# Small products in 32-row tiles, evacuation on ScalarE, residual added by an accumulating transfer, x loads moved in the queue

**Profiler page.** How to read it: one execution, slowest core, us unless ns; L and a number is a source line. 1 busy time by engine, 2 the same in 40 slices (tenths; PEclk the granted TensorE clock), 3 DMA queues, 4 the chain that set the end, 5 groups by cost and what they waited for, 6 DMA issues and landing times.

```text
span 1515.1 us, 28782 instructions
## 1 busy us (share of the span) xinstructions
PE 1455.5 (96%) x11468; PEld 625.1 (41%) x11468; DVE 1358.7 (90%) x1268; ACT 1049.6 (69%) x1586; POOL 376.1 (25%) x359
## 2 busy tenths in 40 slices
PE   5879888999999999999999999999999999999998
PEld 2323334444444444444444444444444444444443
DVE  4999999999998999999998999989999899999930
ACT  6767567676787767776777767777678775656533
POOL 5000603216131330505122070411503133050010
PEclk9989999999999999999999999999999999999999
DMA  7456455675777668675778667776677665756468
GB/s 264 140 181 189 122 174 181 198 232 169 249 220 229 191 195 252 208 230 167 220 224 253 181 201 216 226 217 210 185 233 227 222 197 176 219 162 205 138 180 264
DMA packets 226869, 308.60 MB, mean 204 GB/s; under 512 B 17200, under 2 KB 169136, under 8 KB 226736
## 3 DMA queue, kind: packets, MB, share of 16 engines
q1 hardware_dynamic: 225184, 305.22, 65.6%
q0 software_dynamic: 1552, 1.55, 0.4%
HBM read 190.28 MB, written 38.14 MB: 151 GB/s over the span
## 4 chain that ended last, share of the span: by engine, by line
PE 80%; DVE 16%; issue 1%; DMA 1%; ACT 1%; POOL 0%; SPq 0%; DVEq 0%; ACTq 0%; POOLq 0%
PE z L409 40%; PE dc L449 22%; PE dw L482 14%; DVE nb L800 3%; PE z L482 3%; DVE nb L820 2%; DVE nb L822 2%; DVE nb L817 2%; DVE xv L807 1%; DVE nb L826 1%; DVE nb L824 1%; DVE yr L844 1%; DVE nb L808 1%; PE sm L532 1%; DMA yr<-in_planes 1%
## 5 line engine op out<-in xcount | busy, mean ns | idle before, releaser
L409 PE MATMUL z<-xv,wos 128*64 128x384 f32 x4608 | 762.2, 487 | 6.8 <-DMA xv<-in_x 6.8
L409 PEld LDWEIGHTS z<-xv,wos 128*64 128x64 f32 x4608 | 327.3, 136 | 425.2 <-issue 417.6
L449 PE MATMUL dc<-sr,wds 128*32 128x384 f32 x2304 | 403.9, 496 | 30.9 <-DVE yr L844 29.9
L449 PE MATMUL dc<-sh,wds 128*32 128x384 f32 x2304 | 403.5, 496 | 0.0
L800 DVE COPY_PREDICATED nb<-mu,xv 128x2280 f32<-128x2280 uint16 x96 | 268.8, 2800 | 13.9 <-ACT mu L622 13.8
L615 ACT ACTIVATE du<-z,ob 128x768 f32<-128x768 f32 x96 | 86.5, 901 | 232.5 <-PE z L409 229.4
L449 PEld LDWEIGHTS dc<-sr,wds 128*32 128x32 f32 x2304 | 136.1, 110 | 259.6 <-issue 258.9
L482 PE MATMUL dw<-yr,wy 128*64 128x388 f32 x616 | 229.6, 494 | 0.0
L482 PE MATMUL dw<-yh,wy 128*64 128x388 f32 x616 | 229.6, 494 | 0.0
L636 ACT ACTIVATE nb<-xv 128x2292 f32<-128x2292 f32 x96 | 202.6, 2111 | 11.0 <-DVE sr L833 9.7
L615 ACT ACTIVATE dv<-z,ob 128x768 f32<-128x768 f32 x96 | 86.4, 900 | 125.0 <-PE z L409 125.0
(11 more groups left out here) (122 smaller groups left out, 1599.5 us busy)
## 6 DMA issues: line engine op xcount, KB each, us to landing
xv<-in_x SPq DMA_DIRECT2D x272, 384.0 KB, 4.6
yr<-in_xr SPq DMA_DIRECT2D x96, 392.0 KB, 6.5
out<-ot SPq DMA_DIRECT2D x96, 388.0 KB, 6.1
yh<-yr SPq DMA_DIRECT2D x178, 196.0 KB, 5.7
st<-in_planes SPq DMA_DIRECT2D x56, 576.0 KB, 7.8
sh<-sr SPq DMA_DIRECT2D x160, 194.0 KB, 2.8
sh<-sr SPq DMA_DIRECT2D x32, 145.5 KB, 2.5
yr<-in_planes SPq DMA_DIRECT2D x8, 576.0 KB, 10.0
```

What stands on the lines that cost most here:

```text
L409: last = nc.tensor.matmul(acc[m], weights[:, kx, :], view[:, :, kx:kx + W], start=kx == 0, stop=kx == 2)
L449: last = nc.tensor.matmul(dc[m, q, 0:NB * PAIRS], weights[:, kx, q], view[:, :, cols], start=first, stop=final)
```

**Old kernel.**

| what | before |
|---|---|
| time, median of 3 | 1517.85 us (1517.3 to 1518.15) |
| profiled execution: time, span | 1516.9 us, 1515.1 us |
| busy: TensorE, VectorE, ScalarE, GpSimd | 96%, 90%, 69%, 25% |
| mean granted TensorE clock | 0.991 |
| hardware queue's share of 16 DMA engines | 65.6% |
| TensorE busy, 200 to 250 us | 44.23 of 50 us |
| TensorE busy, 450 to 700 us | 250 of 250 us |
| TensorE busy, 1440 to 1515 us | 70 of 75 us |
| chain of waits: TensorE, VectorE | 80%, 16% |
| evacuation of dc on VectorE (192 of them), mean of one | 613 ns |
| a step in the middle without small products (667.41 to 681.95 us) | 14.54 us |

**Computes.**

```python
x = x + L0(_gn(x))     # x: (8, 32, 192, 192) f32; _gn: 16 groups of 2 channels
x = x + L1(_gn(x))
# L0: off = 2*(sigmoid(conv3x3(x, w_off) + b_off) - 0.5): one (dx, dy) for each pixel and channel,
#     bilinear sampling at (pixel - off), reflected at the borders, then conv3x3(sampled, w_dcn) + b_dcn
# L1: pooled = mean over the image; hdn = relu(pooled @ w1 + b1);
#     kernels = (hdn @ w2 + b2): a 3x3 depthwise kernel for each channel of each image
```

**Patch.**

- SyncE no longer loads the residual. ScalarE evacuates dc with the bias into yr (and sums it); GpSimd then issues a transfer that adds the residual from memory onto yr. The square waits for that transfer.
- The sums of y are now those without the residual, so the mean of x is put back where the mean of y is used (`my`, `xdev`, `pooled_x`, with one more product in `hidden`, over w1x).
- All small products run in tiles of 32 rows of the output (quarters), where they had 128 or 64.
- SyncE issues the load of x for chunk i+2 ahead of the shift of the sampled rows of chunk i-1.

```diff
 
-            def residual(n):
-                b, j = divmod(n, CHUNKS)
-                k = y_at(n)
-                wait(sp, dw_mm, Q * (n - YS + 1))
-                if n >= YS:
-                    sp.wait_ge(y_sh[(n - YS) % HS], ring(n - YS, HS, h_dmas))
-                sp.dma_start(yr[:, k:k + NB], xr[b, j]).then_inc(r_in[n % YS], 16)
-
             def s_shift(n):
...
                         y_shift(n)
+                if i + 2 < TOTAL:
+                    x_load(i + 2)
                 if i:
                     s_shift(i - 1)
-                if i + 2 < TOTAL:
-                    x_load(i + 2)
-                if 0 <= i - DCN_STEP:
-                    residual(i - DCN_STEP)
                 if b + 1 < B and o < STILES:
...
             y_shift(TAIL + 2)
-            residual(LAST - 2)
             store(TAIL - 1)
-            residual(LAST - 1)
             y_shift(TAIL + 3)
...
             s_shift(LAST)
-            residual(LAST)
             for n in range(TAIL + 4, TOTAL - CHUNKS):
...
             halves = (slice(0, 2 * C), slice(2 * C, P))
+            quarters = [slice(C * g, C * g + C) for g in range(G)]
 
...
                 small_turn(what, b)
-                nc.tensor.matmul(sm[:, col:col + src.shape[1]], kc[:, K_AVG], src, start=True, stop=True)\
-                    .then_inc(small, 1)
+                for m in quarters:
+                    last = nc.tensor.matmul(sm[m, col:col + src.shape[1]], kc[:, K_AVG][:, m], src, start=True, stop=True)
+                last.then_inc(small, 1)
 
...
                 for i in range(2):
-                    for m in halves:
-                        nc.tensor.matmul(sm[m, C_OB + i:C_OB + i + 1], wo_sum[:, i], mean, start=True, stop=True)
+                    for g, m in enumerate(quarters):
+                        half = slice(C * (g % 2), C * (g % 2) + C)
+                        nc.tensor.matmul(sm[m, C_OB + i:C_OB + i + 1], wo_sum[:, i, half], mean, start=True, stop=True)
                 for q in range(Q):
-                    for g in range(G):
-                        last = nc.tensor.matmul(sm[C * g:C * g + C, C_DB + q:C_DB + q + 1], wd_sum[:, q], mean,
+                    for m in quarters:
+                        last = nc.tensor.matmul(sm[m, C_DB + q:C_DB + q + 1], wd_sum[:, q], mean,
                                                 start=True, stop=True)
...
             def hidden(b):
-                pe.wait_ge(y_step, Y_STEPS * b + 7)
+                pe.wait_ge(y_step, Y_STEPS * b + 8)
                 if b == 0:
...
                 small_turn("hid", b)
-                for q in range(Q):
-                    last = nc.tensor.matmul(sm[:, C_HID:C_HID + 1], w1r[:, q], pooled[:, q:q + 1],
-                                            start=q == 0, stop=q == Q - 1)
+                for m in quarters:
+                    for q in range(Q):
+                        nc.tensor.matmul(sm[m, C_HID:C_HID + 1], w1r[:, q, m], pooled[:, q:q + 1],
+                                         start=q == 0, stop=False)
+                    last = nc.tensor.matmul(sm[m, C_HID:C_HID + 1], w1xr[:, m], pooled_x[:], start=False, stop=True)
                 last.then_inc(small, 1)
...
                 for t in range(TAPS // 2):
-                    last = nc.tensor.matmul(sm[:, C_TAP + t:C_TAP + TAPS:TAPS // 2], w2r[:, t, :], hid[:],
-                                            start=True, stop=True)
+                    for m in quarters:
+                        last = nc.tensor.matmul(sm[m, C_TAP + t:C_TAP + TAPS:TAPS // 2], w2r[:, t, m], hid[:],
+                                                start=True, stop=True)
                 last.then_inc(small, 1)
...
 
+            def evacuate(n):
+                b, j = divmod(n, CHUNKS)
+                k = y_at(n)
+                wait(act, dw_mm, Q * (n - YS + 1))
+                if n >= YS:
+                    act.wait_ge(y_sh[(n - YS) % HS], ring(n - YS, HS, h_dmas))
+                for q in range(Q):
+                    act.wait_ge(dcn_mm, Q * n + q + 1)
+                    nc.scalar.activation(yr[:, k:k + NB, q, 1:PAIRS + 1],
+                                         dc[:, q, 0:NB * PAIRS].rearrange("p (k w) -> p k w", w=PAIRS),
+                                         ACT.Identity, bias=db[b % 2][:, q:q + 1],
+                                         accum_out=ys1[b % 2][:, q, j:j + 1]).then_inc(y_done, 1)
+
             def y_square(n):
...
                 k = y_at(n)
-                act.wait_ge(y_done, Q * (n + 1))
+                act.wait_ge(r_in[n % YS], ring(n, YS, r_dmas))
                 wait(act, y_sq, n)
...
                 c, e = i - DW_STEP, i - DCN_STEP - 1
+                if e >= 0:
+                    evacuate(e)
                 if b + 1 < B and 1 < o <= STILES + 1:
...
                     wait(act, o_done, Q * CHUNKS * (b - 1))
-                    read("wb", b - 1, wb[:], sm[:, C_WB:C_WB + Q], bias=mvy[:, 0:1])
+                    read("wb", b - 1, wb[:], sm[:, C_WB:C_WB + Q], bias=my[:])
                     act.wait_ge(small_rd, SMALL["wb", b - 1] + 1)
...
 
+            evacuate(LAST - 3)
+            finish_both(TAIL)
             y_square(LAST - 3)
-            finish_both(TAIL)
+            evacuate(LAST - 2)
+            finish_both(TAIL + 1)
             y_square(LAST - 2)
-            finish_both(TAIL + 1)
             finish_both(TAIL + 2)
+            evacuate(LAST - 1)
+            evacuate(LAST)
             y_square(LAST - 1)
...
             act.wait_ge(o_done, Q * CHUNKS * (B - 1))
-            read("wb", B - 1, wb[:], sm[:, C_WB:C_WB + Q], bias=mvy[:, 0:1])
+            read("wb", B - 1, wb[:], sm[:, C_WB:C_WB + Q], bias=my[:])
             act.wait_ge(small_rd, SMALL["wb", B - 1] + 1)
...
 
-            def evacuate(n):
-                b, j = divmod(n, CHUNKS)
-                k = y_at(n)
-                dve.wait_ge(r_in[n % YS], ring(n, YS, r_dmas))
-                if j == 0:
-                    dve.wait_ge(small_rd, SMALL["ob", b] + 1)
-                for q in range(Q):
-                    y = yr[:, k:k + NB, q, 1:PAIRS + 1]
-                    dve.wait_ge(dcn_mm, Q * n + q + 1)
-                    nc.vector.scalar_tensor_tensor(
-                        out=y, in0=dc[:, q, 0:NB * PAIRS].rearrange("p (k w) -> p k w", w=PAIRS),
-                        scalar=db[b % 2][:, q:q + 1], in1=y, op0=ALU.add, op1=ALU.add,
-                        accum_out=ys1[b % 2][:, q, j:j + 1]).then_inc(y_done, 1)
-
-            dve.wait_ge(cleared, 3)
+            dve.wait_ge(cleared, 5)
             dve.wait_ge(piv, 1)
...
 
-            for i in range(TOTAL - 1):
+            for i in range(TOTAL):
                 select(i)
                 blend(i)
-                if 0 <= i - DCN_STEP:
-                    evacuate(i - DCN_STEP)
-            select(LAST)
-            evacuate(LAST - 3)
-            blend(LAST)
-            for n in range(LAST - 2, TOTAL):
-                evacuate(n)
 
...
                 tt(rx[:], xn[:, V_EPS], half[:], ALU.pow).then_inc(x_step, 1)
-                pool.wait_ge(x_step, at + 6)
+                tt(xdev[b % 2][:], xn[:, 0:1], mean, ALU.subtract).then_inc(x_step, 1)
+                pool.wait_ge(x_step, at + 7)
 
...
                 pool.wait_ge(small_rd, SMALL["ym", b] + 1)
-                tt(yn[:, M_REL], mvy[:, 0:1], nmx[b % 2][:], ALU.add).then_inc(y_step, 1)
-                pool.wait_ge(y_step, at + 1)
-                tt(yn[:, M_SQ], yn[:, M_REL], yn[:, M_REL], ALU.mult).then_inc(y_step, 1)
+                tt(my[:], mvy[:, 0:1], mx[b % 2][:], ALU.add).then_inc(y_step, 1)
+                tt(yn[:, M_SQ], mvy[:, 0:1], mvy[:, 0:1], ALU.mult).then_inc(y_step, 1)
                 pool.wait_ge(y_step, at + 2)
...
                 ts(pooled[:], pooled[:], ry[:], None, ALU.mult).then_inc(y_step, 1)
-                ts(my_neg[:], mvy[:, 0:1], -1.0, None, ALU.mult)
+                ts(pooled_x[:], xdev[b % 2][:], ry[:], float(Q), ALU.mult, ALU.mult).then_inc(y_step, 1)
+                ts(my_neg[:], my[:], -1.0, None, ALU.mult)
 
...
                        zero[:, 0:2 * Q * (k1 - k0)].rearrange("p (k e) -> p k e", e=2),
-                       mvy[:, 0:1], None, ALU.add).then_inc(y_row, 1)
+                       my[:], None, ALU.add).then_inc(y_row, 1)
                 wait(pool, e_in[b % 2], 16 * EDGES * (b // 2))
-                ts(ypad[b % 2][:].rearrange("p q w -> p (q w)"), zero[:, 0:Q * PW], mvy[:, 0:1], None,
+                ts(ypad[b % 2][:].rearrange("p q w -> p (q w)"), zero[:, 0:Q * PW], my[:], None,
                    ALU.add).then_inc(y_row, 1)
...
                 tt(tap[:], tapr[:], b2r[:], ALU.add).then_inc(y_step, 1)
-                pool.wait_ge(y_step, at + 8)
+                pool.wait_ge(y_step, at + 9)
                 ts(tap[:], tap[:], ry[:], None, ALU.mult).then_inc(y_step, 1)
-                pool.wait_ge(y_step, at + 9)
+                pool.wait_ge(y_step, at + 10)
```

(37 more changed lines are left out.)

**Predicted.** VectorE was taken to bound the fill until about 287 us, then TensorE without a gap until about 1440 us. Sum: 1517.85 - 18 + 1 + 8 - 3 = about 1506 us, range 1498 to 1519.

**Effect.** Faster: a run takes 1.7% less time than it did.

| | before | after |
|---|---|---|
| time, median | 1517.82 us (1517.3 to 1518.15, 4 runs) | 1492.12 us (1491.64 to 1493.54, 4 runs) |
| ratio | 1 | 0.9833 (95% interval 0.9815 to 0.985) |
| profiled span | 1515.1 us | 1491.7 us |
| busy: PE, DVE, ACT, POOL | 96%, 90%, 69%, 25% | 96%, 84%, 77%, 29% |
| chain of waits: PE, DVE | 80%, 16% | 89%, 4% |

A forecast was written before the change was run, and what follows sets the result against it.

The forecast's parts named there:

- the small products were priced at 0.4 us a batch, 3 us in all: Small-product batches: quarter tiles overlap but are four times as many; about 0.4 us a batch, 3 us in all, saved.
- the bias products lose a little: Within the small products' 3 us gain: the mean products gain and the bias products lose a little.
- VectorE's evacuation in the fill: Pipeline fill, until about 287 us: VectorE sheds dc's evacuation, about 1.3 us a step over 14 steps, 18 us saved.
- gave 1 us back: Against the fill's 18 us: 1 us added because ScalarE now carries evacuation beside the plane sums.
- ScalarE has room for the evacuation: ScalarE: two evacuations a step, about 1.2 us, fit in its average 2.4 us wait for the first offset product.
- The way to slower: Accumulating transfer needs some 14 us, ScalarE stands at every square, 0.6 us reaches TensorE in 77 steps: 46 us; slower 0.14.
- The end: After the last dc product nothing hides the accumulating transfer, estimated at 8 us; 8 us added.
- The earlier x loads relieve nothing: Loads of x issued ahead of the shift: they relieve no wait that ends last, so no gain was counted.

**Why the prediction was wrong.**

**Main cause.** The gain is that of the small products in 32-row tiles. Put into the kernel before by themselves, they took it from 1517.38 to 1499.9 us, 17.5 us; with all the rest of the change and the small products left wide, the kernel took 1515.01 us, 2.4 us less than before. Both together gave 25.7 us, 5.8 us more than the two apart: by the traces one helps the other by 2.9 us in the fill and by 3.1 us behind the last step.

**The step that failed: the small products were priced at 0.4 us a batch, 3 us in all.** The forecast said that quarter tiles overlap but are four times as many, and let the count eat nearly all of the gain. Measured, twelve steps in the middle went from 179.72 to 177.08 us, 2.64 us a batch, and 15.8 us between step 21 and the last step. TensorE has no gap there, so every tenth of a microsecond counts in full. The largest part are the taps: eight wide products stood for 1.88 us, 235 ns each. Cut into 32 quarter products they stood for 0.54 us, 17 ns each, because neighbours in the program write different quarters of the output rows. With the same 32 products ordered so that eight in a row write the same quarter, they took 1.66 us and the kernel 1500.21 us, 8.1 us more than the 1492.12 us of the changed one. The order was varied for the taps alone. The forecast also had the bias products lose a little; the second stage's bias went from 0.56 us (small products wide in the changed kernel) to 0.29 us. The Trainium skill, "TensorEngine Tiling (Array Packing)", Key Properties, says that different tiles can run weight loads and products in parallel; the trace agrees, with 17 ns a product across quarters against 52 ns within one. A price stood in the chain of waits of the kernel before, where one kind of small product, the biases of dc, already ran in quarters. Eight of them (x16, two records each) took 0.24 us, 30 ns each, against 235 ns for a wide tap product:

```profile
365.34 0.24 PE sm L511 x16
```

At 30 ns, 32 tap products would have been put at about 1 us in place of 1.88 us, 0.9 us a batch from the taps alone (an estimate from these rows).

**VectorE's evacuation in the fill: right in size by luck, with another make-up.** The forecast took 18 us off, and gave 1 us back. The fill became 16.3 us shorter, but with all the rest of the change and the small products left wide only 12.7 us; the other 3.6 us are theirs. VectorE's steps did go from 14.44 to 13.2 us, but VectorE set the pace only until 111 us. From there the chain of waits runs over TensorE, whose steps were mostly 11.9 to 14.5 us. It stood twice for others: for 7.58 us until GpSimd had written the border rows of the first image's last chunk at 166.89 us (in the kernel before, TensorE came to that chunk at 177.1 us, when the rows were there), and around 226 to 248 us for the statistics of the first image, on ScalarE and then GpSimd. That TensorE would take over the fill, and make its small products count, was missing from the sum.

**ScalarE has room for the evacuation: right.** It did 192 of them at 571 ns, and its idle time before the first offset product fell from 232.5 to 128.8 us. The steps of the middle without small products stayed at 14.54 us. The way to slower (a transfer so late that ScalarE stands at every square) did not come: the square waited 11.1 us in all.

**The end: right in its sum by luck, 8 us forecast for the transfer, 8.7 us measured from several parts.** The rows are the product that averages the sums and the first of the hidden layer, in the timeline before, then GpSimd's last operand for the hidden layer and its first product after:

```profile
1467.87 0.38 PE L491 MATMUL sm<-yn,kc 128*128 128x2 f32 x2
...
1471.24 0.61 PE L525 MATMUL sm<-pooled,w1r 128*128 128x1 f32 x4 [0.22 <-POOL pooled L971]
```

```profile
1445.67 0.27 POOL L969 TENSOR_SCALAR pooled_x<-xdev,ry 128x1 f32<-128x1 f32 x1
...
1448.08 0.31 PE L521 MATMUL sm<-pooled,w1r 128*32 128x1 f32 x6
```

From the end of the last dc product to the product that averages the sums it took 2.7 us before (1465.17 to 1467.87) and 7.9 us after (the last evacuation starts at 1434.62 us, right behind that product; the average stands at 1442.49 us): 5.2 us more, for the transfer, which landed 4.9 us after its issue and not in the 8 us forecast. Another 2.2 us lie between that product and the first of the hidden layer (3.4 us before, 5.6 us after). GpSimd had its operands ready at 1445.94 us, but TensorE was until 1448.08 us at the sixteen depthwise products ahead of it in its program. They ran at half the clock: 5.37 us, where the next sixteen took 2.76 us. The chain after, and two stretches of TensorE (from:to, length, busy time of the engines, then the granted clock, the DMA share and GB/s):

```profile
1442.78 5.37 PE z L475 x16
...
1448.70 2.76 PE z L475 x16
```

```profile
1442.40:1448.10 5.70, 5.61 (x25) 1.92 (x25) 0.00 (x0) 1.62 (x5) 4.11 (x12) 0.50 0.19 74
1448.60:1451.40 2.80, 2.80 (x24) 1.07 (x20) 0.00 (x0) 1.24 (x4) 0.00 (x0) 1.00 0.58 193
```

The granted clock was 0.50 (1.2 GHz) in the first and 1.00 (2.4 GHz) in the second. Ahead of the first, TensorE had stood for 5.16 us for the late square; in the kernel before it had no such gap, and the clock stayed at 1.00 from 1442 to 1471 us. So the late transfer was paid for twice, by the wait and by the slower products behind it; that the gap made the clock fall is read from this order, not tested by itself. About 1.5 us came ahead of the last dc product, and 0.2 us were won back behind the hidden layer. The small products helped here too: left wide, with all the rest of the change, the end lost 10.9 us.

**The earlier x loads relieve nothing: right.** With them put back behind the shift, the kernel took 1493.4 us (1492.9 to 1496.86), within the scatter of the changed one, though the shift then landed in 2.8 instead of 5.1 us.

**What to carry to other kernels.**

Where TensorE has no gap, look at small products as at any other work: a product over two columns cost 235 ns here when it took the whole width of the array, and its four quarters 17 ns each when neighbours in the program wrote different quarters of the output rows. Price them from the distance between neighbours in the trace, not from the duration of one nor from their count, and keep the order that alternates quarters. Relief of an engine that sets only the filling stretch is worth that stretch alone, and a transfer put between the last product and the last statistics is paid in full at the end, with TensorE at the lower clock behind the wait: here, with the small products left wide, the two nearly cancelled (12.7 us won, 10.9 us lost).

**What had not been expected of the hardware.**

- The length of a record says little about the price of a small product. A tap product leaves two records, of 251 ns each at full width and of 171 ns as a quarter; yet one followed the other after 235 ns at full width, after 52 ns in one and the same quarter, and after 17 ns in alternating quarters.
- The accumulating transfer was no slower in landing than the plain one (5.0 us against 6.5 us, median from issue), though it was issued by GpSimd and the software queue's share rose from 0.4% to 17.3% while the hardware queue's fell from 65.6% to 61.2%.
- GpSimd's small operations on one column took 1.59 to 1.75 us in the fill (the variance of the first image, after) and 0.19 to 0.23 us for the same lines at the end, where VectorE was idle. That VectorE's work is the reason wasn't tested.
